# Bias adds, final scaling and statistics buffers of a routed feed-forward, divided anew among three engines

### What does this kernel compute?

```python
def _layernorm(x, axis=-1, eps=1e-05):
    m = jnp.mean(x, axis=axis, keepdims=True)
    v = jnp.var(x, axis=axis, keepdims=True)
    return (x - m) / jnp.sqrt(v + eps)

def _L0_ffn_ref(hidden_states, Wp1, bp1, Wp2, bp2, W1, b1, W2, b2, Wo, bo):
    last = hidden_states[:, -1, :]
    logits = gelu(last @ Wp1 + bp1) @ Wp2 + bp2
    sel = jnp.argmax(jax.nn.softmax(logits, axis=-1), axis=-1)
    h = gelu(jnp.einsum('bsh,bhf->bsf', hidden_states, W1[sel]) + b1[sel][:, None, :])
    reasoned = jnp.einsum('bsf,bfh->bsh', h, W2[sel]) + b2[sel][:, None, :]
    return hidden_states + 0.3 * (reasoned @ Wo + bo)

x = _layernorm(x + attn(x))
x = _layernorm(x + xattn(x, ctx))
x = _layernorm(x + _L0_ffn_ref(x, ...))
```

### Which lines change?

GpSimd adds both halves of the bias for tiles 0 to 7 before its first `ln3`, so sixteen adds stand there in place of three. For tiles 8 to 15 the halves stay divided, with GpSimd's add now seven tiles ahead of the `ln3` behind it. Eight of the sixteen tiles (3, 5, 7, 9, 11, 12, 13, 14) are scaled by ScalarE, for which GpSimd also computes the negated mean times the root (`nb3`). The small statistics have four buffers for two. GpSimd now waits for each of its powers to be complete before it goes on. The store queue waits for one of two counters.

```diff
+EARLY = 8
+BY_ACT = (3, 5, 7, 9, 11, 12, 13, 14)
...
# ScalarE
+            def scale(t):
+                cols, c = slice(t * D, (t + 1) * D), t % 4
+                act.wait_ge(s["nb3_ok"], by_act(t) + 1)
+                A(x2[:, cols], x2[:, cols], ACT.Identity, bias=nb3[:, c:c + 1], scale=rs3[:, c:c + 1]
+                  ).then_inc(s["out_act"], 1)
...
                 gelus(t)
                 if t + 4 < NT:
                     choose(t + 4, e)
+                if t - 4 in BY_ACT:
+                    scale(t - 4)
+            for t in range(NT - 4, NT):
+                if t in BY_ACT:
+                    scale(t)
...
# GpSimd
+            def add_bias(t, b, e):
+
+                rows, cols = slice(b * S, (b + 1) * S), slice(t * D, (t + 1) * D)
+                done, count = (s["b2_add1"], t + 1) if b else (s["b2_early"], t + 1)
                 apart(pool, s["wait_apart"])
                 pl.tensor_tensor(x2[rows, cols], x2[rows, cols], w12[rows, bass.ds(e + O_B2, D)], ALU.add
-                                 ).then_inc(s["b2_add1"], 1)
-                pool.wait_ge(s["b2_add1"], t + 1)
+                                 ).then_inc(done, 1)
+                pool.wait_ge(done, count)
                 apart(pool, s["wait_apart"])
 
-            def ln3(t, c):
+            def ln3(t):
+                c = t % 4
                 pool.wait_ge(s["ve3_ok"], t + 1)
+                if t - 4 in BY_ACT:
+                    pool.wait_ge(s["out_act"], by_act(t - 4) + 1)
                 pl.tensor_tensor(rs3[:, c:c + 1], ve3[:, c:c + 1], half[:, :], ALU.pow).then_inc(s["rs3_ok"], 1)
+                pool.wait_ge(s["rs3_ok"], t + 1)
+                if t in BY_ACT:
+                    pl.tensor_scalar(nb3[:, c:c + 1], mv3[:, c, 0:1], rs3[:, c:c + 1], -1.0, ALU.mult, ALU.mult
+                                     ).then_inc(s["nb3_ok"], 1)
+                    pool.wait_ge(s["nb3_ok"], by_act(t) + 1)
+                apart(pool, s["wait_apart"])
...
-            for t in range(3):
-                add_bias(t, expert(t))
-            ln3(0, 0)
+            for t in range(EARLY):
+                for b in range(2):
+                    add_bias(t, b, expert(t, b))
+            ln3(0)
             scale2(NT - 1)
             pool.wait_ge(s["x2_keep"], NT)
-            add_bias(3, expert(3))
-            ln3(1, 1)
-            for t in range(4, NT):
-                if t == NT - 2:
-                    pool.wait_ge(s["sel_ok"], 2)
-                add_bias(t, expert(t))
-                ln3(t - 2, t % 2)
-            ln3(NT - 2, 0)
-            ln3(NT - 1, 1)
+            for t in range(1, NT):
+                if t + EARLY - 1 < NT:
+                    if t + EARLY - 1 == NT - 2:
+                        pool.wait_ge(s["sel_ok"], 2)
+                    add_bias(t + EARLY - 1, 1, expert(t + EARLY - 1, 1))
+                ln3(t)
...
# VectorE, choose
-                cols = slice(t * D, (t + 1) * D)
-                v.tensor_tensor(x2[0:S, cols], x2[0:S, cols], w12[0:S, bass.ds(e + O_B2, D)], ALU.add
-                                ).then_inc(s["b2_add0"], 1)
+                if t >= EARLY:
+                    cols = slice(t * D, (t + 1) * D)
+                    v.tensor_tensor(x2[0:S, cols], x2[0:S, cols], w12[0:S, bass.ds(e + O_B2, D)], ALU.add
+                                    ).then_inc(s["b2_add0"], 1)
...
# VectorE, tile
                 v.bn_stats(st3[:, :], x2[:, cols]).then_inc(s["st3_ok"], 1)
-                if t:
+                if t and t - 1 not in BY_ACT:
                     scale(t - 1)
                 dve.wait_ge(s["st3_ok"], t + 1)
+                if t - 4 in BY_ACT:
+                    dve.wait_ge(s["nb3_ok"], by_act(t - 4) + 1)
                 apart(dve, s["wait_apart"])
-                v.bn_aggr(mv3[:, c, :], st3[:, :]).then_inc(s["mv3_ok"], 1)
+                v.bn_aggr(mv3[:, t % 4, :], st3[:, :]).then_inc(s["mv3_ok"], 1)
```

More of the change, by code:

```diff
@@ L50, with by_act @@
 LEAD = 3
+EARLY = 8
+BY_ACT = (3, 5, 7, 9, 11, 12, 13, 14)
 GROUPS = ((0, B - 4), (B - 4, 4))
+def by_act(t):
+    return sum(u < t for u in BY_ACT)
 def need(eng, sem, value):
@@ L165, in build @@
         ve1, ve2, rs1, rs2 = (sb(n, [P, 1]) for n in ("ve1", "ve2", "rs1", "rs2"))
-        mv3, ve3, rs3 = sb("mv3", [P, 2, 2]), sb("ve3", [P, 2]), sb("rs3", [P, 2])
+        mv3, ve3, rs3, nb3 = sb("mv3", [P, 4, 2]), sb("ve3", [P, 4]), sb("rs3", [P, 4]), sb("nb3", [P, 4])
         half = sb("half", [P, 1])
@@ L194, in build @@
             z2_ok st2_ok mv2_ok ve2_ok rs2_ok x2_ok x2_keep x2t_ps x2t_sb
-            w2_ps w2_sb b2_ps fbo3_ok b2_sb b2_add0 b2_add1 hid_ps hid_sb lg_ps lg_sb lm_ok pexp_ok ls_ok lr_ok prob_ok pm_ok ix_ok ixw0_ok ixw_ok ixr_ok sel_ok
-            wsel0_ok wsel1_ok h_ps h_sb f_ps y3_ok st3_ok mv3_ok ve3_ok rs3_ok out_ok out_st""".split()
+            w2_ps w2_sb b2_ps fbo3_ok b2_sb b2_early b2_add0 b2_add1 hid_ps hid_sb lg_ps lg_sb lm_ok pexp_ok ls_ok lr_ok prob_ok pm_ok ix_ok ixw0_ok ixw_ok ixr_ok sel_ok
+            wsel0_ok wsel1_ok h_ps h_sb f_ps y3_ok st3_ok mv3_ok ve3_ok rs3_ok nb3_ok out_act out_dve out_st""".split()
         s = {n: sem(n) for n in names}
@@ L253, in _ @@
             sp.dma_start(w2t, din["W2T"].rearrange("e h f -> h e f")).then_inc(s["c_w2t"], 16)
-            with sp.Fori(0, NT) as t:
-                sp.wait_ge(s["out_ok"], t + 1)
-                sp.dma_start(out_dram[bass.ds(t * P, P), :], x2[:, bass.ds(t * D, D)]).then_inc(s["out_st"], 16)
+            for t in range(NT):
+                if t in BY_ACT:
+                    sp.wait_ge(s["out_act"], by_act(t) + 1)
+                else:
+                    sp.wait_ge(s["out_dve"], t - by_act(t) + 1)
+                sp.dma_start(out_dram[t * P:(t + 1) * P, :], x2[:, t * D:(t + 1) * D]).then_inc(s["out_st"], 16)
             sp.wait_ge(s["out_st"], 16 * NT)
@@ L541, in step, with expert @@
                     scale2(t - 1)
[L542 to L547, removed]
+            def expert(t, b):
+                return pool.value_load(sel[0:1, 2 * t + b:2 * t + b + 1], min_val=0, max_val=(E - 1) * WEXP)
+            def add_bias(t, b, e):
+                rows, cols = slice(b * S, (b + 1) * S), slice(t * D, (t + 1) * D)
+                done, count = (s["b2_add1"], t + 1) if b else (s["b2_early"], t + 1)
                 apart(pool, s["wait_apart"])
                 pl.tensor_tensor(x2[rows, cols], x2[rows, cols], w12[rows, bass.ds(e + O_B2, D)], ALU.add
-                                 ).then_inc(s["b2_add1"], 1)
-                pool.wait_ge(s["b2_add1"], t + 1)
+                                 ).then_inc(done, 1)
+                pool.wait_ge(done, count)
                 apart(pool, s["wait_apart"])
-            def ln3(t, c):
+            def ln3(t):
+                c = t % 4
                 pool.wait_ge(s["ve3_ok"], t + 1)
+                if t - 4 in BY_ACT:
+                    pool.wait_ge(s["out_act"], by_act(t - 4) + 1)
                 pl.tensor_tensor(rs3[:, c:c + 1], ve3[:, c:c + 1], half[:, :], ALU.pow).then_inc(s["rs3_ok"], 1)
+                pool.wait_ge(s["rs3_ok"], t + 1)
+                if t in BY_ACT:
+                    pl.tensor_scalar(nb3[:, c:c + 1], mv3[:, c, 0:1], rs3[:, c:c + 1], -1.0, ALU.mult, ALU.mult
+                                     ).then_inc(s["nb3_ok"], 1)
+                    pool.wait_ge(s["nb3_ok"], by_act(t) + 1)
+                apart(pool, s["wait_apart"])
             normalise1(0, 0)
@@ L860, in choose @@
                 v.tensor_copy(wsel[:, t % WS, 0, :], w12[:, bass.ds(e, WSEL)]).then_inc(s["wsel0_ok"], 1)
-                cols = slice(t * D, (t + 1) * D)
-                v.tensor_tensor(x2[0:S, cols], x2[0:S, cols], w12[0:S, bass.ds(e + O_B2, D)], ALU.add
-                                ).then_inc(s["b2_add0"], 1)
+                if t >= EARLY:
+                    cols = slice(t * D, (t + 1) * D)
+                    v.tensor_tensor(x2[0:S, cols], x2[0:S, cols], w12[0:S, bass.ds(e + O_B2, D)], ALU.add
+                                    ).then_inc(s["b2_add0"], 1)
             def scale(t):
-                c = t % 2
+                c = t % 4
                 dve.wait_ge(s["rs3_ok"], t + 1)
@@ L869, in scale @@
                 v.tensor_scalar(x2[:, cols], x2[:, cols], mv3[:, c, 0:1], rs3[:, c:c + 1], ALU.subtract, ALU.mult
-                                ).then_inc(s["out_ok"], 1)
+                                ).then_inc(s["out_dve"], 1)
             def tile(t, ahead=None, e=None):
@@ L875, in tile @@
                 dve.wait_ge(s["f_ps"], t + 1)
-                dve.wait_ge(s["b2_add0"], t + 1)
+                if t < EARLY:
+                    dve.wait_ge(s["b2_early"], t + 1)
+                else:
+                    dve.wait_ge(s["b2_add0"], t - EARLY + 1)
                 dve.wait_ge(s["b2_add1"], t + 1)
@@ L889, in tile @@
                 v.bn_stats(st3[:, :], x2[:, cols]).then_inc(s["st3_ok"], 1)
-                if t:
+                if t and t - 1 not in BY_ACT:
```

(6 more changed lines are left out.)

### Where does the old version spend its time?

How to read it: one execution, slowest core, us unless ns; L and a number is a source line. 1 busy time by engine, 2 the same in 40 slices (tenths; PEclk the granted TensorE clock), 3 DMA queues, 4 the chain that set the end, 5 groups by cost and what they waited for, 6 DMA issues and landing times.

```text
span 356.0 us, 9848 instructions
## 1 busy us (share of the span) xinstructions
PE 310.8 (87%) x3530; PEld 248.2 (70%) x3530; DVE 254.2 (71%) x674; ACT 198.2 (56%) x436; POOL 121.6 (34%) x179
## 2 busy tenths in 40 slices
PE   2787799989998999999999999999999889498781
PEld 2674678677777767786788677868776769386660
DVE  0356458868896879597868777887788783845785
ACT  2444556465656556565647564656555447566860
POOL 3005042524242343424342514260515241304354
PEclk9988999999999999999999999999999989859996
DMA  7690001000100010001000100010000300000011
GB/s 223 150 224 2 2 16 32 2 2 17 32 1 0 15 29 0 0 15 29 0 0 15 29 0 0 15 29 0 12 18 1 119 2 2 1 1 17 24 40 44
DMA packets 18021, 10.31 MB, mean 29 GB/s; under 512 B 5392, under 2 KB 17808, under 8 KB 18000
## 3 DMA queue, kind: packets, MB, share of 16 engines
q1 hardware_dynamic: 15536, 8.91, 9.0%
q10 hardware_dynamic: 2336, 0.93, 1.3%
q0 software_dynamic: 128, 0.20, 0.2%
HBM read 8.46 MB, written 1.57 MB: 28 GB/s over the span
## 4 chain that ended last, share of the span: by engine, by line
PE 34%; issue 26%; DVE 14%; POOL 10%; ACT 8%; DMA 3%; POOLq 2%; DVEq 1%; ACTq 1%
PE AV L935 5%; PE TR L1115 5%; PE SC L1145 4%; PE AV L937 4%; PE AV L936 4%; POOL kbd L505 4%; POOL rs L533 2%; DMA rel_scratch<-rel 2%; ACT at L346 2%; ACT Y L279 2%; DVE mx L643 2%; PE SC L982 2%; DVE s L648 2%; DVE s L601 2%; POOL x L549 2%
## 5 line engine op out<-in xcount | busy, mean ns | idle before, releaser
L533 POOL TENSOR_TENSOR rs<-ve,half 128x1 f32<-128x1 f32 x16 | 8.8, 549 | 120.3 <-DVE ve L769 120.3
L514 POOL TENSOR_TENSOR p<-s,rc 128x512 f32<-128x512 f32 x32 | 33.3, 1043 | 41.8 <-DVE rc L626 41.7
L296 ACT ACTIVATE s<-s 128x512 f32<-128x512 f32 x32 | 20.1, 630 | 36.3 <-DVE s L648 36.3
L1115 PE MATMUL TR<-wo,at 128*128 128x128 f32 x256 | 33.2, 284 | 5.5 <-ACT at L346 4.9
L279 ACT ACTIVATE Y<-AV 128x512 f32<-128x512 f32 x48 | 28.2, 597 | 17.3 <-PE AV L937 16.4
L1115 PEld LDWEIGHTS TR<-wo,at 128*128 128x128 f32 x256 | 30.4, 195 | 9.0 <-ACT at L346 9.0
L505 POOL TENSOR_TENSOR kbd<-ktb,headmask 128x512 f32<-128x512 f32 x32 | 32.7, 1041 | 8.4 <-ACT ktb L288 8.4
L935 PE MATMUL AV<-xhi,mhi 128*128 128x256 f32 x96 | 31.2, 325 | 3.6 <-ACT Y L279 3.6
L982 PE MATMUL SC<-Y,xts 128*64 128x256 f32 x256 | 32.1, 394 | 2.2 <-ACT ktb L288 2.2
L1095 PEld LDWEIGHTS AV<-pt,V 64*64 64x64 f32 x1024 | 28.4, 134 | 4.6 <-issue 3.7
L1095 PE MATMUL AV<-pt,V 64*64 64x64 f32 x1024 | 30.5, 221 | 0.4 <-ACT x2t L310 0.4
(11 more groups left out here) (153 smaller groups left out, 787.7 us busy)
## 6 DMA issues: line engine op xcount, KB each, us to landing
ctxt<-in_ctxT SPq DMA_DIRECT2D x8, 128.0 KB, 2.3
xk<-in_x SPq DMA_DIRECT2D x8, 128.0 KB, 2.1
w<-in_W SPq DMA_DIRECT2D x1, 1024.0 KB, 5.8
Y<-in_W2T SPq DMA_DIRECT2D x1, 1024.0 KB, 6.5
out_x<-x SPq DMA_DIRECT2D x16, 64.0 KB, 1.5
xt_in<-in_xT SPq DMA_DIRECT2D x7, 128.0 KB, 2.3
w<-in_WkT SPq DMA_DIRECT2D x1, 512.0 KB, 4.3
w<-in_WqT SPq DMA_DIRECT2D x1, 512.0 KB, 5.8
```

What stands on the lines that cost most here:

```text
L514: pl.tensor_tensor(p1[:, js, :, :].rearrange("p j b k -> p (j b) k"), s1[:, js, :, :].rearrange("p j b k -> p (j b) k"), rc1[:, js, :].rea ...
L1115: last = mm(TR[:, 0, 0:D], at[:, j, :, :].rearrange("p b q -> p (b q)"), wo[:, j, :], start=(j == 0), stop=(j == J - 1))
```

### What were the times without the change?

| | |
|---|---|
| median of three | 357.6 us (356.23 to 357.87) |
| the profiled execution | 357.77 us, span 356.0 us |
| granted TensorE clock | 0.962 of full |
| busy: TensorE | 310.8 us (87%) |
| busy: VectorE | 254.2 us (71%) |
| busy: ScalarE | 198.2 us (56%) |
| busy: GpSimd | 121.6 us (34%) |
| chain that ended last | TensorE 34%, issue 26%, VectorE 14%, GpSimd 10% |

### Faster or slower?

New time over old: 1.0123, so slower.

The changed kernel took 360.94 us (median of 20 executions, 357.53 to 362.83), the kernel before 355.99 us (20 executions, 353.21 to 357.91). The ratio is 1.0123, with a 95% interval of 1.0097 to 1.0149, so the change costs 4.4 us (0.0123 x 355.99), at least 3.5 and at most 5.3. (The two medians lie 4.95 us apart, inside that interval; the averages of the twenty times lie 4.39 us apart.) The profiled execution took 359.93 us, with a span of 358.0 us.

What follows compares the result with a forecast made beforehand. The prediction took the last 50 us as bound by VectorE's chain over the tiles, held up by GpSimd around the last routing and in the last five tiles. 3.0 + 0.5 - 1.3 = 2.2 us slower: 359.8 us, range 357.7 to 361.5.

Steps and rivals of the forecast that it cites:

- The delay of tile 0's scaling: Before the last routing: VectorE's scaling of tile 0 waits for GpSimd's power behind sixteen adds, losing 2.7 to 3.9 us.
- The 0.5 us that tile 3 was to give back by no longer waiting for its bias: At the last routing: about 0.5 us comes back since tile 3 no longer waits for its bias.
- the 3.0 us that were taken for the routing: At the last routing: net loss of 3.0 us, from tile 0's late scaling less what tile 3 gives back.
- GpSimd falling behind between tile 4 and tile 10: Between routing and tile 10: GpSimd, with an add, a completed power and often more per tile, may lose 0.5 us.
- Nothing gained by leaving out a scaling on VectorE between routing and tile 10: Between routing and tile 10: statistics to aggregate takes 0.46 us with a scaling, 0.29 plus 0.15 us waiting without.
- The tail: Tiles 10 to 15: spacing falls from 1.44 to 1.2 us without GpSimd's adds, gaining 1.3 us with the last tile.
- The way to the other side: Early adds overlap offset reads, routing not delayed; tail's 1.3 us plus 1.0 us from four earlier scalings gives 355.3 us.

### Why was the prediction right, and where its terms were off?

The forecast was 359.8 us, slower by 2.2 us; the kernel took 360.94 us, slower by 4.4 us by the ratio 1.0123 (1.0097 to 1.0149) to the 355.99 us of before. The direction and the mechanism were right: GpSimd's sixteen adds hold up the last routing, GpSimd falls behind VectorE in the middle, and the tail gets shorter. Two terms were too small. That the time itself came so close is partly luck: the forecast started from 357.6 us, the median of three executions of the kernel before, while twenty gave 355.99 us. As a change, the top of its range, 361.5 us, was 3.9 us slower, and 4.4 us (3.5 to 5.3) were measured.

**The main cause.** Of 3.86 us lost in the traces, 3.64 us is a late last routing; in the stretches behind it a loss of 1.55 us and a gain of 1.33 us nearly cancel. GpSimd adds the output bias of eight tiles, sixteen adds, before it raises the first variance to its power. Each add reads its expert's offset into a register only after the add before it is complete, so an add of about 0.45 us takes 1.31 us from start to start, and all sixteen 20.17 us. VectorE then waits 3.94 us for the power of tile 0, and the last routing stands behind that wait: tile 4, the first behind it, begins 3.64 us later, counted from the first add. With nothing changed but the place of the reads (each next offset read while an add runs) the kernel took 356.8 us beside 356.76 us of the kernel before, a ratio of 0.9995 (0.9967 to 1.0023), and the stretch from the first add to tile 4 was back at 26.12 us (26.65 us before, 30.29 us with the change).

**The delay of tile 0's scaling**, forecast at 2.7 to 3.9 us from an add of 1.26 us, was 3.77 us (from the first add 17.17 us before and 20.94 us after). This step held, near the top of what it gave: two adds were stretched, to 0.84 and 0.68 us from about 0.41.

**The 0.5 us that tile 3 was to give back by no longer waiting for its bias** did not come. This step failed, and it makes up most of the difference between the 3.0 us that were taken for the routing and the 3.64 us measured. Before, tile 3's combine (VectorE adding the second product to `x2`) started 0.60 us after VectorE's operation ahead of it, and the trace named GpSimd's add as the releaser, which had ended 0.55 us earlier; after, with the add long done, the same 0.60 us stands there, now as "issue". In program order VectorE reads an offset of its own at that place. That this read ended last and hid the wait for the bias fits both traces, but no run moved it. The row of before:

```profile
328.39 0.29 DVE L879 SCALAR_TENSOR_TENSOR x<-SC,x 128x128 f32<-128x128 f32 x1 [0.60 <-POOL x L549]
```

**GpSimd falling behind between tile 4 and tile 10** was forecast at 0.5 us and measured 1.55 us (11.05 to 12.60 us). This is the term that was mis-sized most. The forecast named the completed power but gave the round no sum, and it took VectorE's own work to set the pace there. Before the change GpSimd awaited its power too, but read the next add's offset first; the change awaits the power and reads then, so the gap before an add grew from 0.26 to 0.85 us. With that, and with the scaled mean for every second tile, rounds took 2.0 to 2.8 us against VectorE's 1.81 us. With all offsets read ahead of the wait again, the early ones too, and every power still awaited, the stretch was 10.96 us and the whole kernel took 353.55 us beside 356.76 us of the kernel before, a ratio of 0.9896 (0.9855 to 0.9936). With all scalings back on VectorE and the reads left behind the wait, so that GpSimd has no scaled mean to compute, the stretch was 11.27 us. So the late read and the scaled mean make the loss together, and taking away either gives most of it back.

**Nothing gained by leaving out a scaling on VectorE between routing and tile 10**: right. From the statistics of a tile to their aggregation VectorE took 0.44 us without the scaling (339.66 to 340.10 us), 0.46 us with it; the scaling had filled a wait.

**The tail**, from tile 10 to the end, forecast to gain 1.3 us, gained 1.33 us (11.73 to 10.40 us), with tiles 1.23 us apart where 1.2 was estimated. About three quarters of it come from GpSimd having no adds left there: with all scalings on VectorE the tail still took only 10.75 us, 0.98 us less than before.

**The way to the other side** that was named, early adds that overlap their offset reads, for 355.3 us, is what the kernel with the early reads moved does. It ended at the time of before, 356.8 beside 356.76 us: the routing wasn't delayed and the tail gained 1.29 us, but where the forecast had 1.0 us gained by scalings left out earlier, against its own reading that such a scaling saves next to nothing, the middle, tile 4 to tile 10, lost 1.54 us (12.59 us).

So the sum is 3.64 + 1.55 - 1.33 = 3.86 us in the traces, where 3.0 + 0.5 - 1.3 = 2.2 us was forecast; the 0.5 us between the traces and the ratio is within its interval. The rest of the change isn't innocent either: with the adds left as before the change, the scaling on ScalarE and the wait that now stands ahead of the read took 361.3 us beside 356.76 us, a ratio of 1.0111 (1.0066 to 1.0156), since GpSimd's longer rounds then hold up the tail (15.36 us).

### What carries over to other kernels?

Before small operations are handed to an engine that looks idle, multiply their number by the spacing from start to start in the trace, not by their duration, and ask what already queues behind them on that engine: here sixteen operations of 0.45 us held back one power of 0.55 us that the whole rest waited for. In this kernel a register read placed behind a wait was paid in full; placed in front of it, it ran while the engine worked, and that move, made for the early adds and in the loop, turned a loss of 1.2% into a gain of about 1%. So when a wait is moved, look at what it now stands ahead of: the wait for each power was there before too, with a gap of 0.26 us in place of 0.85 us, because the read stood in front of it. And when an operation beside a dependency's wait is taken away, expect nothing back: the wait stays.

### What did the runs show of the hardware beyond that?

An offset read shows on the chain as two pieces of GpSimd's sequencer, 0.30 and 0.16 us. Moved in front of the wait, the read shortened the gap between dependent adds only from 0.84 to 0.43 us, and behind a power of 0.55 us in the loop from 0.85 to 0.35 us. The 0.41 us saved is as long as the add itself, which fits a read that runs only as long as the add does; what fills the rest of the gap was not taken apart.

GpSimd's adds of the same shape took 0.40 to 0.46 us mostly, but 0.84 and 0.68 us for the third and fourth with the change, and 1.59 us for the third before it, while VectorE was subtracting with two inputs from SBUF (L677 after, L648 before) and copying weights (L889 after, L860 before). In the loop after, an add at 343.13 us took 0.66 us beside VectorE's own bias add of two inputs, which took 0.50 us in place of 0.28. The Trainium skill's page "SBUF — State Buffer", section "Who interferes with whom", says that a VectorE instruction with two SBUF inputs contends with a GpSimd instruction that reads SBUF, and that copies can contend too. The traces fit that, but no run here took VectorE's work away to show it, and the two stretched early adds made up about 0.7 us of the delay.
